# First attention: half of the products with values moved into the next sequence's step

### What does this kernel compute?

```python
def _L0_xattn_ref(q, k, v, w_q, b_q, w_k, b_k, w_v, b_v, w_out, b_out):
    qh = (q @ w_q.T + b_q).reshape(B, S, N_HEAD, D_HEAD)
    kh = (k @ w_k.T + b_k).reshape(B, S, N_HEAD, D_HEAD)
    vh = (v @ w_v.T + b_v).reshape(B, S, N_HEAD, D_HEAD)
    scores = jnp.einsum('bqhd,bkhd->bhqk', qh, kh) / jnp.sqrt(jnp.asarray(D_HEAD, qh.dtype))
    attn = jax.nn.softmax(scores, axis=-1)
    out = jnp.einsum('bhqk,bkhd->bqhd', attn, vh).reshape(B, S, D_MODEL)
    return out @ w_out.T + b_out

x = x + _L0_xattn_ref(_layernorm(x, axis=-1), ctx_1024, ctx_1024, ...)
```

### What does the change do?

In TensorE's program, the value products of quads 2 and 3 leave the end of the step of their sequence. They run in the next step, between the natural scores and the projections. Those of quad 1 move behind the turning of the maxima. In VectorE's program the row maximum is split into two functions, and the normalisation of a sequence runs one step later, between the two; the update of x follows behind.

```diff
-        def row_max(g, b, c):
+        def row_max(g, b):
             n = nm[:, b % 2 * H:b % 2 * H + H]
             v.wait_ge(nat.sem, nat.at(g, (b + 1) * QUADS))
             for t in range(QUADS):
...
+        def split_max(g, b, c):
+            n = nm[:, b % 2 * H:b % 2 * H + H]
             v.wait_ge(nmt.sem, nmt.at(g, b - 1))
             v.wait_ge(mx.sem, mx.at(g, (b + 1) * QUADS))
...
         def step(g, b, c):
             if more(g, b + 1):
-                row_max(g, b + 1, c)
+                row_max(g, b + 1)
+            if b:
+                normalise(g, b - 1, c)
+            if more(g, b + 1):
+                split_max(g, b + 1, c)
             if b:
                 update(g, b - 1)
-            normalise(g, b, c)
 
         c = Chain(v, chain, 0)
-        row_max(0, 0, c)
+        row_max(0, 0)
+        split_max(0, 0, c)
         step(0, 0, c)
         run_sequences(v, step, chain, c.n)
+        normalise(G - 1, GB - 1, Chain(v, chain, G - 1, chain.per - 1))
         update(G - 1, GB - 1)
...
             turned_scores(g, b, 0)
             if more(g, b + 1):
                 natural(g, b + 1)
+            if b:
+                for q in range(2, QUADS):
+                    weigh(g, b - 1, q)
             if more(g, b + 2):
                 project(g, b + 2)
             turned_scores(g, b, 1)
             if b:
                 turn_out(g, b - 1)
-            for q in range(2):
-                weigh(g, b, q)
+            weigh(g, b, 0)
             if more(g, b + 1):
                 turn_max(g, b + 1)
+            weigh(g, b, 1)
             if b:
                 project_out(g, b - 1)
-            for q in range(2, QUADS):
-                weigh(g, b, q)
...
         run_sequences(t, step)
+        for q in range(2, QUADS):
+            weigh(G - 1, GB - 1, q)
         turn_out(G - 1, GB - 1)
```

### What does the profiler show before the change?

How to read it: one execution, slowest core, us unless ns; L and a number is a source line. 1 busy time by engine, 2 the same in 40 slices (tenths; PEclk the granted TensorE clock), 3 DMA queues, 4 the chain that set the end, 5 groups by cost and what they waited for, 6 DMA issues and landing times.

```text
span 3441.6 us, 73856 instructions
## 1 busy us (share of the span) xinstructions
PE 2477.2 (72%) x23784; PEld 2097.1 (61%) x23785; DVE 1562.8 (45%) x4604; ACT 1196.2 (35%) x2315; POOL 959.6 (28%) x1095
## 2 busy tenths in 40 slices
PE   4999995788888459439999999839553326577770
PEld 3888874787778436328888888836332213576660
DVE  3233325676777633463334434344455555122225
ACT  2222221676777323223333333213122222244330
POOL 1000002100000354510000000042217776377772
PEclk8566656899999679759999999959755557799985
DMA  1000000000000212200000000121201133333325
GB/s 71 0 0 0 0 6 15 16 15 13 13 15 16 100 51 65 82 0 1 0 0 0 0 0 0 46 97 40 106 10 47 47 82 85 87 100 98 98 74 220
DMA packets 123045, 147.75 MB, mean 43 GB/s; under 512 B 27200, under 2 KB 103548, under 8 KB 121148
## 3 DMA queue, kind: packets, MB, share of 16 engines
q1 hardware_dynamic: 97779, 98.63, 10.1%
q0 software_dynamic: 25088, 46.59, 4.1%
HBM read 90.24 MB, written 59.36 MB: 43 GB/s over the span
## 4 chain that ended last, share of the span: by engine, by line
PE 54%; issue 14%; DVE 13%; POOL 8%; ACT 4%; DMA 3%; SPq 2%; DVEq 1%; POOLq 0%; ACTq 0%
PE psum L442 5%; PE psum L1406 4%; POOL m_sorted_x L2005 4%; PE psum L1359 3%; PE psum L1334 3%; PE psum L1392 3%; PE psum L425 3%; PE psum L2158 3%; POOL m_y L2028 3%; PE psum L831 2%; PE psum L849 2%; PE psum L2178 2%; PE psum L2152 2%; PE psum L1383 2%; PE psum L409 2%
## 5 line engine op out<-in xcount | busy, mean ns | idle before, releaser
L2005 POOL DMA_INDIRECT m_sorted_x<-scratch x352 | 344.5, 979 | 127.7 <-issue 101.3
L938 ACT ACTIVATE scratch<-psum 128x1024 bf16<-128x1024 f32 x320 | 322.2, 1046 | 30.3 <-PE psum L831 29.7
L2474 DVE COPY scratch<-psum 88x512 f32<-88x512 f32 (+2 forms) x156 | 107.3, 688 | 424.2 <-PE psum L2165 416.5
L2028 POOL DMA_INDIRECT m_y<-xnT,scratch x224 | 220.6, 985 | 229.5 <-ACT xnT L2270 163.7
L831 PE MATMUL psum<-scratch 128*128 128x128 bf16 x2560 | 211.3, 229 | 73.5 <-ACT scratch L938 52.7
L2158 PE MATMUL psum<-scratch,xnT 128*128 x784 | 189.7, 388 | 94.1 <-issue 64.6
L849 PE MATMUL psum<-scratch 128*128 128x32 bf16 x7680 | 245.4, 178 | 0.1
L849 PEld LDWEIGHTS psum<-scratch 128*128 128x128 bf16 x7680 | 231.0, 97 | 0.2 <-ACT scratch L938 0.2
L2028 POOL DMA_INDIRECT m_y<-scratch x200 | 196.9, 984 | 96.0 <-issue 49.1
L250 PE MATMUL psum<-consts,ln_xn 128*128 128x128 f32 x192 | 61.1, 457 | 222.6 <-DVE ln_xn L223 207.3
L831 PEld LDWEIGHTS psum<-scratch 128*128 128x128 bf16 x2560 | 164.7, 102 | 91.3 <-ACT scratch L938 57.9
(11 more groups left out here) (345 smaller groups left out, 5501.9 us busy)
## 6 DMA issues: line engine op xcount, KB each, us to landing
scratch<-m_sorted_x SPq DMA_DIRECT2D x432, 65.0 KB, 1.8
scratch<-m_y SPq DMA_DIRECT2D x16, 1024.0 KB, 5.7
scratch<-in_m_up SPq DMA_DIRECT2D x1, 5808.0 KB
m_sorted_x<-scratch POOLq DMA_INDIRECT x352
m_sorted_x<-in_m_pad SPq DMA_DIRECT2D x83, 65.0 KB, 2.6
scratch<-scratch SPq DMA_DIRECT2D x32, 168.0 KB, 2.5
scratch<-in_ctx SPq DMA_DIRECT2D x2, 2048.0 KB, 11.4
scratch<-m_y SPq DMA_DIRECT2D x16, 256.0 KB, 3.1
```

What stands on the lines that cost most here:

```text
L938: nc.scalar.activation(oh[n % 4], places_at[n % 2], ACT.Relu).then_inc(rla.sem, 1)
L2005: nc.gpsimd.indirect_dma_start(out=sorted_x, out_offset=bass.IndirectOffsetOnAxis(ap=index[i][:, n:n + 1], axis=0), in_=staged[i][:, n * R ...
L2028: nc.gpsimd.indirect_dma_start(out=y_rows, out_offset=bass.IndirectOffsetOnAxis(ap=y_index[q][:, i:i + 1], axis=0), in_=ys[q % RING][:, i ...
L2474: nc.vector.tensor_copy(hTs[u % 2][0:rows], bank[6 + u % 2][0:rows, :]).then_inc(hc.sem, 1)
```

### How long did it take before?

| what | value |
|---|---|
| median of the timed runs | 3441.01 us |
| the profiled execution: its own time | 3443.38 us |
| the profiled execution: its span | 3441.6 us |
| TensorE matmul busy (PE), whole span | 2477.2 us, 72% |
| TensorE weight load busy (PEld), whole span | 2097.1 us, 61% |
| VectorE busy (DVE), whole span | 1562.8 us, 45% |
| ScalarE busy (ACT), whole span | 1196.2 us, 35% |
| GpSimd busy (POOL), whole span | 959.6 us, 28% |
| mean granted TensorE clock, whole span | 0.792 of full |
| L442 matmul, value products, x1024 records | 178.5 us, 312 ns each |
| L425 matmul, turned scores, x256 records | 107.5 us, 928 ns each |
| L409 matmul, natural scores, x1024 records | 70.9 us, 432 ns each |

### What was predicted before the run?

TensorE was taken to bound the first attention without waits. Moved work sums to zero at equal clock; losing the rise, 2.2 us in about 26 sequences, taken as 60 us, gave 3500 us, range 3436 to 3525 us.

### Did it help?

Slower: a run takes 2.6% more time than it did.

The changed kernel takes 3528.66 us (median of 8 runs, 3523.67 to 3531.02) against 3440.2 us for the kernel before (median of 8, 3433.79 to 3441.71). The ratio is 1.0259, with a 95% interval of 1.0248 to 1.027: slower by 88 us. The range of the prediction ended at 3525 us.

What follows compares the result with a forecast made beforehand.

Steps and rivals of the forecast that it cites:

- What bounds the stage: First attention: TensorE is busy all 14.00 us of a stretch and waits for nothing, so moving products fills no gap.
- The rise is lost in most sequences: First attention: value products between natural scores and projections cost the rise to 2.4 GHz in most sequences; slower, chance 0.73.
- The price per sequence: First attention: without the rise, about 102 matmul instructions take 15.5 us against 13.3, 2.2 us more, up to 2.8.
- 57 to 73: First attention: loss in us over the about 26 sequences that enjoy the rise now.
- At an equal clock the sum is zero: First attention: the 3.21 us of the last 16 value-product instructions are moved, not removed; no instruction is added.
- 60 us: First attention: the loss taken from the range of 57 to 73 us for the lost rises.
- natural scores and projections back to back: First attention: the only long run of work filling all array rows, just before the clock rises at about 215.5 us.

### Why was the prediction right about the cause and too small in size?

**Main cause, shown.** The changed kernel took 3528.66 us against 3440.2 us. The change puts 16 value-product instructions (eight heads, nine columns each, the thinnest work of the stage) between the natural scores and the projections. With them there TensorE's clock no longer rises from 1.2 to 2.4 GHz once per sequence. A step of one sequence goes from 13.6 to 16.8 us, 3.0 of the 3.2 us by the clock. With these products alone put behind the projections and all else of the change kept, the step was 13.61 us and the kernel took 3442.67 us, the time of before.

**What bounds the stage: right.** It was said that TensorE waits for nothing there, so filling gaps brings nothing. After the change it is still busy for 14.00 us of 14. The later normalisation is free: with it kept and the moved products behind the projections, the kernel took the time of before (ratio 1.0005).

**The rise is lost in most sequences: right, and more than most.** It was forecast from what stood just ahead of the rise. No step of the stage shows it: 27 steps in a row took 16.8 us. The clock column misleads here, it reads 1.00 through the stage. The durations show the low level: four turned-score instructions take 2.01 us, as they did at 0.50, and not 1.06 us.

**The price per sequence: the term that failed.** The prediction took 2.2 us, at most 2.8 (its 88 instructions give 2.9), by dividing about 102 instructions by the instructions counted in windows of 14 us. A window of 14 us isn't a whole number of steps, so the count depends on which parts fall into it, and a step at the low clock came out as 15.5 us. Read from one update of x to the next, such a step of the old order takes 16.6 us, and a step with the rise 13.60 us: 3.0 us. That reading was in the trace of before. Over the 26 steps that had the rise, this is 78 us, not 57 to 73. The time of 3528.66 us is 88 us above the kernel before; the range had room for 84.

**"At an equal clock the sum is zero": nearly.** The prediction held that moved work costs what it did. The changed order takes 16.80 us at the low clock, where the old one takes 16.60: a term of 0.2 us that was put at nothing. Over the same 26 steps that is 5 us. With the first steps (3.2 us for a rise near 72 us that also went missing, and 0.4 us) this comes to 86.5 us; the traces show 86.3. The 2.3 us per step that 60 us stood for should have been 3.2.

**Why the rise is lost: only half right.** The prediction named natural scores and projections back to back, as the only work that fills all rows of the array. Two runs contradict that. With the projections moved behind the second turned scores the pair was split and the steps stayed at 13.6 us; the clock was up before the projections began. With the moved products ahead of the natural scores the pair was whole and the steps were 17.11 us for 24 sequences. So that the reason given led to the right direction was in part luck: the change cuts the named pair, but also a longer stretch of work without thin products, and the pair alone isn't what counts. The orders can be put side by side by that stretch, the longest of a step, whatever other work it holds. The lengths are from the timelines, at the low clock:

| order | longest stretch without thin products, us | what the steps did |
|---|---|---|
| changed kernel | 5.4 | no rise; 27 steps of 16.80 us |
| the same, one product fewer | 5.4 | one rise near 72 us, then none in 27 steps of 16.37 us |
| moved products ahead of natural scores | 6.7 | one rise near 88 us, 24 steps of 17.11 us, then four near 14.1 to 14.6 us |
| the same, one product fewer | 6.7 | 7 of 27 steps with a rise |
| moved products behind projections | 7.2 | one step of 16.62 us, then 13.5 to 13.6 us |
| kernel before, projections behind the second turned scores | 8.1 (its first step) | steps of 13.6 to 13.7 us |
| kernel before | 9.0 | two steps of 16.6 us, then 26 of 12.7 to 14.4 us |
| kernel before, quad 1 behind the turning of the maxima | 9.0 | steps of 13.5 to 13.6 us, but for four of 16.60 us |

The orders with the shorter stretches rise seldom or never and those with the longer ones nearly always. That the length of the stretch decides isn't shown: no run changed it alone, and its place in the step and the length of the step changed with it. What the runs do show is that the order isn't all: the same code lost the rise for four steps and found it again, after the rise had come a little later in each step. Why the rise is lost in the changed order stays open to that extent; that the place of the 16 instructions loses it is shown.

### What carries over to other kernels?

Where TensorE is saturated and its clock changes within a step, moving work can't fill a gap, but it can cost the higher clock. Watch where thin products stand, not into how many pieces they are cut: three pieces cost nothing with the moved one behind the projections (3442.67 us), and 88 us with it between natural scores and projections. Price such a move by whole steps, from one marker to the next, at both levels; not by counts in windows. Where the clock column stands at one value for a whole stage, check it against the duration of an instruction known at both levels.

### What did the runs show of the hardware?

- The clock column can be wrong early in a profile. In the changed kernel it reads 1.00 while turned scores take 2.01 us, their duration at 0.50. In the run with the products ahead of the natural scores it reads 1.00 from 78 to 80 us, where the same instructions take 2.08 us, and 0.50 only from about 91 us on, its first change. The Trainium skill, "TensorE: Matmul & The Clock Gate", section "Seeing it yourself", warns that the recorded events have been seen to be unreliable and should be cross-checked; these numbers agree.
- A rise can't be counted on per step even with unchanged code: with only the value products of quad 1 moved behind the turning of the maxima, four steps of 16.60 us stand among steps of 13.6 us.
- The clock can rise behind work on 32 rows: with the projections moved behind the second turned scores it was up, two projection instructions in 0.49 us instead of 0.80, when only turned and natural scores had run since the last thin products.
- At the same low clock the order of the work changes a step by 0.2 us, 16.60 against 16.80 us. In the chain of waits eight heads take 3.51 us right behind the natural scores and 3.21 us behind the output projection. How much of the 0.2 us falls to them depends on the view: from one start to the next, in the timeline, it is 3.43 against 3.35 us.
